# Late weights loaded later, a sum moved within the chunk, and the dense products as row tiles, in a DLRM tower kernel

**Profiler page.** How to read it: one execution, slowest core, us unless ns; L and a number is a source line. 1 busy time by engine, 2 the same in 40 slices (tenths; PEclk the granted TensorE clock), 3 DMA queues, 4 the chain that set the end, 5 groups by cost and what they waited for, 6 DMA issues and landing times.

```text
span 720.9 us, 16917 instructions
## 1 busy us (share of the span) xinstructions
PE 681.6 (95%) x3101; PEld 485.2 (67%) x3101; DVE 564.1 (78%) x1520; ACT 455.5 (63%) x1444; POOL 490.4 (68%) x428
## 2 busy tenths in 40 slices
PE   0888999999989999999989999999999999999998
PEld 0455767666766777667777777667787777777763
DVE  3566999899748989999748998799948998989800
ACT  1346667777546876777546776677637776768802
POOL 6768688868747788868737788767748555556600
PEclk9899999999999999999999999999999999999999
DMA  8512030302103030202103021211202020210000
GB/s 281 184 53 60 5 99 8 97 11 81 27 14 94 6 99 10 86 21 72 36 7 101 7 85 23 76 31 45 64 3 87 19 77 25 70 33 1 2 1 0
DMA packets 34940, 37.87 MB, mean 53 GB/s; under 512 B 18109, under 2 KB 21181, under 8 KB 34566
## 3 DMA queue, kind: packets, MB, share of 16 engines
q1 hardware_dynamic: 29702, 35.32, 15.4%
q0 software_dynamic: 5120, 1.32, 1.7%
HBM read 9.49 MB, written 0.00 MB: 13 GB/s over the span
## 4 chain that ended last, share of the span: by engine, by line
PE 74%; issue 10%; POOL 5%; DVE 5%; ACT 2%; DVEq 2%; DMA 1%; POOLq 0%; ACTq 0%
PE ps L805 49%; PE ps L771 12%; PE ps L786 5%; DVE acc L682 4%; PE ps L780 4%; POOL acc L392 3%; PE ps L871 2%; POOL emb L373 1%; POOL emb_first L367 1%; DMA emb_first<-in_tables,rows_first 1%; DVEq L269 1%; PE ps L895 1%; ACT tmp_z L514 1%; DVE x2t L651 1%; PE ps L740 1%
## 5 line engine op out<-in xcount | busy, mean ns | idle before, releaser
L392 POOL TENSOR_TENSOR acc<-acc,tmp_z 128x512 f32<-128x512 f32 x256 | 331.0, 1293 | 155.5 <-ACT tmp_z L514 141.8
L514 ACT ACTIVATE tmp_z<-ps,x0t 128x128 f32<-128x128 f32 x1024 | 292.6, 370 | 142.2 <-PE ps L805 123.6
L682 DVE SCALAR_TENSOR_TENSOR acc<-ps,x0t,acc 128x128 f32<-128x128 f32 x1152 | 327.1, 343 | 53.4 <-PE ps L805 40.4
L805 PE MATMUL ps<-k1h,x1h 128*128 128x512 f32 x640 | 309.1, 483 | 9.8 <-DVE acc L682 5.5
L805 PE MATMUL ps<-k1l,x1h 128*128 128x512 f32 x640 | 254.0, 397 | 0.0
L805 PE MATMUL ps<-k1h,x1l 128*128 128x512 f32 x640 | 253.5, 396 | 0.0
L805 PEld LDWEIGHTS ps<-k1h,x1h 128*128 128x128 f32 x640 | 120.8, 189 | 71.7 <-DVE acc L682 32.7
L373 POOL DMA_INDIRECT emb<-in_tables,rows_now x140 | 133.8, 956 | 32.2 <-issue 12.2
L805 PEld LDWEIGHTS ps<-k1l,x1h 128*128 128x128 f32 x640 | 121.4, 190 | 42.3 <-issue 19.2
L805 PEld LDWEIGHTS ps<-k1h,x1l 128*128 128x128 f32 x640 | 121.1, 189 | 29.6
L771 PE MATMUL ps<-p,k0w 120*128 120x512 f32 x224 | 118.1, 609 | 0.9 <-DVE p L624 0.9
(11 more groups left out here) (62 smaller groups left out, 187.7 us busy)
## 6 DMA issues: line engine op xcount, KB each, us to landing
v<-u SPq DMA_DIRECT2D x315, 80.0 KB
k1raw<-in_k SPq DMA_DIRECT2D x1, 2560.0 KB, 13.2
k2w<-in_k SPq DMA_DIRECT2D x1, 2560.0 KB
emb<-in_tables,rows_now POOLq DMA_INDIRECT x140
diag<-x0t SPq DMA_DIRECT2D x128, 10.0 KB
w<-in_W_top SPq DMA_DIRECT2D x1, 768.0 KB
consts<-in_consts SPq DMA_DIRECT2D x1, 564.0 KB, 4.7
w<-in_W_top SPq DMA_DIRECT2D x1, 512.0 KB
```

Of the source, the lines that this page charges most:

```text
L392: nc.gpsimd.tensor_tensor(acc[:, n % 2, ACC:, :], acc[:, n % 2, ACC:, :], tmp_z[:, (adds(k) - 1) % TMP_RING, :, :], ALU.add).then_inc(s_ad ...
L514: last_ = nc.scalar.activation(out[:, r, :], ps[:, k % BLK_BANKS, r * H:(r + 1) * H], ACT.Copy, scale=x0t[:, q % 2, n, m:m + 1])
L682: nc.vector.scalar_tensor_tensor(out=out, in0=src, scalar=factor, in1=out, op0=ALU.mult, op1=ALU.add).then_inc(s_y4, 1)
L805: mm = nc.tensor.matmul(ps[:, k % BLK_BANKS, :], x_[:, q % 2, cols], w_[:, R * b:R * (b + 1), :].rearrange("p m o -> p (m o)"), start=(i = ...
```

**Starting point.**

| what | value |
|---|---|
| time, median of 3 (lowest to highest) | 719.6 us (719.37 to 720.44) |
| profiled execution: its time / its span | 722.76 us / 720.9 us |
| TensorE matmul busy | 681.6 us (95%) |
| VectorE busy | 564.1 us (78%) |
| GpSimd busy | 490.4 us (68%) |
| ScalarE busy | 455.5 us (63%) |
| mean granted TensorE clock, share of full | 0.988 |
| first block's first matmul starts | 42.52 us |
| layer 3 of the last tile starts / ends | 691.05 / 701.05 us |

**Task.**

```python
e = stack([tbl_m[ids[:, m]] for m in range(40)], axis=1)      # 512 x 40 x 16, float32
x = e
for k in (k0, k1, k2):                    # 128x40x40, 128x128x40, 128x128x40
    x = einsum('bhd,bmd,ohm->bod', x, e, k)
    z.append(sum(x, axis=-1))             # 512 x 128 each
h = concatenate(z + [dense_ctx], axis=1)  # 512 x (384 + 16)
h = maximum(h @ W_top1 + b_top1, 0)       # 400 x 512
h = maximum(h @ W_top2 + b_top2, 0)       # 512 x 256
y = h @ W_top3                            # 256 x 1
```

**Patch.** k1 is loaded in five pieces with a semaphore each, and ACT waits for each piece. The loads of k2, W_top1, W_top2, W_top3, the biases and the dense inputs are issued behind the spreading of the first chunk's x0t, and TensorE's wait for them stands at layer 3. z1's sum of a chunk is no longer made right behind the low part of x1 but at the chunk's fifth block. In the perceptron's first layer, the 16 rows of the dense part and its weights are laid out four times at 32-row steps, so that the four products lie in four row tiles; products with z2 and z3 are parted into the first 368 columns (known before the last groups) and the last 144.

```diff
+AT_Z1 = 4
+DROWS = P // (N1 // P)
+KNOWN = (TILES - 1) * P - LAG
...
-        dense = sb("dense", [DENSE, B])
+        dense = sb("dense", [P, B])
-        w1d = sb("w1d", [DENSE, N1])
+        w1d = sb("w1d", [P, P])
...
             load(mask[:, :], "mask", s_mask)
-            load(k1raw[:, :, :], "k1", s_k1)
-            load(k2w[:, :, :], "k2", s_tail)
-            sp.dma_start(w1[:, :, :], t_["W_top1"][0:3 * P, :].rearrange("(k p) n -> p k n", p=P)
-                         ).then_inc(s_tail, 16)
-            sp.dma_start(w1d[:, :], t_["W_top1"][3 * P:3 * P + DENSE, :]).then_inc(s_tail, 16)
-            sp.dma_start(w2[:, :, :], t_["W_top2"].rearrange("(k p) n -> p k n", p=P)).then_inc(s_tail, 16)
-            load(w3[:, :], "w3", s_tail)
-            load(b1[:, :], "b1", s_tail)
-            load(b2[:, :], "b2", s_tail)
-            load(dense[:, :], "dense", s_tail)
-
+            for i in range(5):
+                m = slice(i * M // 5, (i + 1) * M // 5)
+                sp.dma_start(k1raw[:, m, :], t_["k1"][:, m, :]).then_inc(s_k1[i], 16)
...
             spread(0, BASE + 2)
             load_ids(slice(P, 2 * P), lot(0, 1))
+            load(k2w[:, :, :], "k2", s_tail)
+            sp.dma_start(w1[:, :, :], t_["W_top1"][0:3 * P, :].rearrange("(k p) n -> p k n", p=P)
+                         ).then_inc(s_tail, 16)
+            load(w1d[:, :], "w1d", s_tail)
+            sp.dma_start(w2[:, :, :], t_["W_top2"].rearrange("(k p) n -> p k n", p=P)).then_inc(s_tail, 16)
+            load(w3[:, :], "w3", s_tail)
+            load(b1[:, :], "b1", s_tail)
+            load(b2[:, :], "b2", s_tail)
+            load(dense[:, :], "dense", s_tail)
             tile_loop(sp, tile)
...
-            act.wait_ge(s_k1, 16)
             for i in range(5):
                 m = slice(i * M // 5, (i + 1) * M // 5)
+                act.wait_ge(s_k1[i], 16)
                 nc.scalar.copy(k1h[:, m, :], k1raw[:, m, :]).then_inc(s_k1h, 1)
...
-            def rest_x1(c, slot, cols):
+            def rest_x1(c, slot):
                 wait_alone(dve, s_x1h, c + (BASE + 1))
                 nc.vector.tensor_tensor(x1l[:, slot, :], ps[:, ACC1, :], x1h[:, slot, :].bitcast(F32),
                                         ALU.subtract).then_inc(s_x1l, 1)
+
+            def sum_x1(cols):
                 nc.vector.tensor_reduce(z1[:, cols], ps[:, ACC1, :].rearrange("p (b d) -> p b d", d=D),
                                         AX.X, ALU.add).then_inc(s_z1, 1)
...
+                    if s == AT_Z1:
+                        sum_x1(slice(c * (CH // D), (c + 1) * (CH // D)) if last
+                               else bass.ds(c * (CH // D), CH // D))
...
+                            pe.wait_ge(s_tail, 8 * 16)
                             pe.wait_ge(s_z3, t + BASE)
...
-            pe.wait_ge(s_tail, 8 * 16)
-
             pe.wait_ge(s_took, BASE + MISC0)
             tile_loop(pe, tile)
...
-            def top1(i, k, start=False, stop=False):
-                w, z = ((w1[:, 0, :], z1[:, :]), (w1[:, 1, :], z2[:, LAG:]), (w1[:, 2, :], z3[:, LAG:]),
-                        (w1d[:, :], dense[:, :]))[k]
-                return nc.tensor.matmul(ps[:, H1_BANKS[i], :], w[:, i * P:(i + 1) * P], z, start=start, stop=stop)
-
-            for i in range(2):
+            early, late, whole = slice(0, KNOWN), slice(KNOWN, B), slice(0, B)
+
+            def top1(i, k, cols=whole, start=False):
+                z = (z1, z2[:, LAG:], z3[:, LAG:])[k]
+                return nc.tensor.matmul(ps[:, H1_BANKS[i], cols], w1[:, k, i * P:(i + 1) * P], z[:, cols],
+                                        start=start, stop=(k == 2 and cols.stop == B))
+
+            def top1_dense(i):
+                rows = slice(i * DROWS, (i + 1) * DROWS)
+                nc.tensor.matmul(ps[:, H1_BANKS[i], :], w1d[rows, :], dense[rows, :], start=False, stop=False)
+
+            pe.wait_ge(s_z2, BASE + TILES - 1)
+            for i in range(3):
                 top1(i, 0, start=True)
-                top1(i, 3)
+            for i in range(3):
+                top1(i, 1, early)
             contract(TILES - 1, TG, BASE + TILES * TG + 1, end + 1)
-            top1(2, 0, start=True)
-            top1(2, 3)
+            for i in range(3):
+                top1(i, 2, early)
             pe.wait_ge(s_took, end + 1)
             layer3(MISC, P + LAG, range(M)).then_inc(s_misc, 1)
...
             top1(3, 0, start=True)
-            top1(3, 3)
+            for i in range(N1 // P):
+                top1_dense(i)
+            top1(3, 1, early)
             pe.wait_ge(s_z2, BASE + TILES)
             for i in range(N1 // P):
-                top1(i, 1)
+                top1(i, 1, late)
+            top1(3, 2, early)
             pe.wait_ge(s_z3, BASE + TILES)
             for i in range(N1 // P):
-                top1(i, 2, stop=True).then_inc(s_h1_ps, 1)
+                top1(i, 2, late).then_inc(s_h1_ps, 1)
```

More of the change, by code:

```diff
@@ L221, in build @@
         s_k0 = sem("s_k0")
-        s_k1 = sem("s_k1")
+        s_k1 = [sem(f"s_k1{i}") for i in range(5)]
         s_mask = sem("s_mask")
@@ L690, in tile @@
                         if s == AT_X1 + 1:
-                            rest_x1(c + 1, (q + 1) % 2, bass.ds((c + 1) * (CH // D), CH // D) if not last
-                                    else slice((c + 1) * (CH // D), (c + 2) * (CH // D)))
+                            rest_x1(c + 1, (q + 1) % 2)
                     if q % 2 == 0 and not (last and q == CHUNKS - 2):
@@ L709, in _ @@
             split2_first(1)
-            rest_x1(0, 0, slice(0, CH // D))
+            rest_x1(0, 0)
             tile_loop(dve, tile)
@@ L919, in lay_out @@
     a["base"] = np.broadcast_to(starts.reshape(HT, 1, HK), (HT, HROWS, HK)).reshape(P, HK)
-    a["dense"] = inputs["dense_ctx"].T
+    a["dense"] = np.zeros((P, B), np.float32)
+    a["w1d"] = np.zeros((P, P), np.float32)
+    for i in range(N1 // P):
+        a["dense"][i * DROWS:i * DROWS + DENSE] = inputs["dense_ctx"].T
+        a["w1d"][i * DROWS:i * DROWS + DENSE] = inputs["W_top1"][3 * P:, i * P:(i + 1) * P]
     k0 = inputs["L0_rec_k0"].transpose(1, 2, 0)
```

**Effect.** New time over old: 0.9883, so faster.

The changed kernel took 711.36 us (median of four, 709.58 to 711.96) against 719.49 us before (median of four): 8.1 us less, a ratio of 0.9883 with a 95% interval of 0.986 to 0.9907. The profiled executions differ by more, 720.9 against 710.1 us of span, because the profiled execution of before (722.76 us) was itself 3.3 us above its median.

What follows compares the result with a forecast made beforehand. TensorE was taken to bound the kernel through its 16 chunks (95% busy). From 719.6 us, less 5.5 (front), plus 1.2 (give-back), less 2.5 (tail), came 712.8 us, between 709.5 and 716.5.

Steps and rivals of the forecast that it cites:

- The two legs of the front: Ahead of the first block: gather lands at 17 to 18.5 us, k1's low part ends at about 19; first split 5.5 us sooner.
- The gather's late landing put down to the late loads: Ahead of the first block: last first gather landed 9.04 us after issue while late weights' loads (about 3.9 MB) filled DMA engines.
- The give-back of 1 to 1.5 us: Loss against the earlier start: colder TensorE after earlier warm-up, first shifts of u1 queued behind the moved loads; 1.2 in the sum.
- The tail: Products behind layer 3: 8.6 us become 5.0 to 7.5, plus 0.3 for the first ReLU; saves 0.8 to 3.3, likely 2.5.
- the term of the dense products: In the tail, the dense products together take 0.9 to 3.4 us after the change.
- z1's sum at the fifth block: In each chunk, the sum (0.7 us of DVE) only changes its place: 0.
- The case for a slower kernel: First chunk: moved loads delay v some 8 us and slow gathers, VectorE stalls, about 722 us; chance of slower 0.06.

**Why the prediction came out as it did.**

The forecast was 712.8 us, within 709.5 to 716.5; the time was 711.4. The main cause of the 8.1 us is twofold. The first block starts 5.57 us sooner, at 36.95 us instead of 42.52, because the two things its preparation waits for, the gathered rows (24.2 us before, 18.1 now) and behind them on VectorE the low parts of k1 (24.5 us before, 19.8 now), both come earlier. And the perceptron's tail is 3.5 us shorter, 33.9 us instead of 37.4. Part of the front's gain, 1.8 us in the profiles, was lost again within the first chunk. Each half was also measured alone: with the loads moved and k1 in five pieces, but the old tail, the kernel took 0.9938 of the time before (0.991 to 0.9965); with the new tail added 713.2 us instead of 717.3 on that chip.

- **The two legs of the front.** I forecast that with the loads away the gather lands at 17 to 18.5 us and that k1's low parts end at 19, so that the first difference (the gathered rows less their bf16 part) starts some 5.5 us sooner. It started at 19.73 instead of 24.77, 5.04 us sooner. That both legs are needed is shown: with the loads moved alone the first difference stayed at 24.89 us, held by the low parts, and the time was 0.9983 of before (0.9949 to 1.0016); with k1 in pieces alone it came at 21.67 us, held by the gather; with both it came at 19.79 us and the first block 5.19 us sooner.
- **The gather's late landing put down to the late loads: right for the larger part, too narrow.** The last of the first ten gathers landed 9.04 us behind its issue (which began at 15.13 us; I had read 14.83 us, where the issue of the gather before it ends), and I put all of that down to the late loads. With these loads moved alone it landed at 19.0 us instead of 24.2, 4.5 us behind its issue. But with k1 in five pieces and every late load in its old place, it landed 6.71 us behind, at 21.1 us, and the first block came at 38.85 us, 3.67 us sooner than before; with both, 18.1 to 18.7 us in all five profiles. So the form of k1's load, which I had put at nothing for the gather, has a share too. Why is argued, not shown: with k1 in pieces the packets of the plain loads were smaller, 8.19 MB in 3945 up to 34 us instead of 8.15 MB in 3022, about 2.1 KB instead of 2.7. The page "DMA: Bandwidth & Descriptors" of the Trainium skill, section "Queues, rings and completion order", says that a DMA engine alternates between queues by whole packets; a packet there is a batch of descriptors, which need not be the profile's packet. This case agrees as far as the shorter wait goes, but no run varied the packet alone.
- **The give-back of 1 to 1.5 us: 1.8 us in the profiles, and only partly for the reasons given.** I gave two reasons: a colder TensorE after the earlier warm-up, and the shifts of u1 held back behind the moved loads. Ahead of the first block TensorE was no colder: it ran at half the clock for all of 28 to 34 us before, now only between 24 and 28, and from the first difference to the first block it took 17.22 us, before 17.75. The shifts did hold VectorE for 1.6 us and TensorE for 1.2 us in one profile of the changed kernel; in its other profile a wait as long is put down to ScalarE. But with the loads moved and k1 in pieces, with the old place of z1's sum and the old tail, VectorE waited 2.5 us for the same copies, and the first chunk took only 42.8 us. A later wait there, for GpSimd's sums (5.4 us of VectorE's time before, 2.9 in that run), seems to take up such a delay. What goes with the length of the first chunk is the clock. It took 42.8 us in the four profiles that had half the clock neither in its first blocks nor at about 70 us, 43.7 before, which had it only at 72 to 76 us, and 45.5 in the three that had it at both places. These three are the two profiles of the changed kernel, and that of k1 in pieces alone, in which z1's sum has its old place; so the sum's place is not what it takes. TensorE had been idle for about 2 us before the first block in all eight, also in those that kept the full clock, and other kernels with as early a warm-up kept it. What tips it is open, and so there is luck in how near the give-back came.
- **The tail: right in its mechanism, the term of the dense products sized too high.** I gave the four dense products 0.9 to 3.4 us and the stretch behind layer 3 a gain of 0.8 to 3.3, likely 2.5. As row tiles they took 1.07 us (694.25 to 695.32), where one alone took 1.05 before, so all four ran together; the first ReLU cost 0.32 us, as forecast. The stretch went from 8.97 to 5.59 us, 3.4 us less, just over the upper end. The page "TensorE: Matmul & The Clock Gate" of the Trainium skill, section "Why this matters for your kernels", gives 3.07 times for four such tiles; here it is 4 x 1.05 / 1.07 = 3.9 times, and the measurement decides.
- **z1's sum at the fifth block: forecast 0, and 0 within what the runs resolve.** On one chip the changed kernel took 711.21 us and the one with the sum put back 711.75.
- **The case for a slower kernel,** that the moved loads hold v, the shifted copies for chunk 1, back by some 8 us and the kernel takes 722 us, did not come about: the longest wait for them was 1.6 us in the changed kernel. The first shift was issued at 39.79 us, behind the loads, before at 44.61.

**What to carry to other kernels.**

Where a start waits for two chains that end within half a microsecond of each other (here 24.2 and 24.5 us), look past the one that the chain of waits names: removing what mainly held that one brought nothing alone, and together with the edit to the other chain it brought 5.2 us. An edit meant for one chain can also move the other: k1 in pieces, meant for the low parts, also brought the gather 3 us forward. Products with few rows to contract, one behind the other, are worth laying out as row tiles: four cost what one did. And read a gain ahead of a pipeline at the first point where all engines run: here 5.6 us at the first block were 3.8 at the second chunk.

**What the runs showed of the hardware.**

The latency of a small gather depended on the bulk loads beside it. The median of the first twenty was 9.2 us with k1 as one load and the late loads behind it, 6.3 with k1 in five pieces, and 4.1 with the late loads moved and k1 as one load. With both edits it was 3.0 to 3.6 in four profiles, but 5.7 in a fifth.

The granted clock fell to half for some 3 to 4 us in the first blocks of a first chunk in three profiles of eight, although TensorE had been idle for as long (2.1 to 2.4 us) in the others. With a second such stretch at about 70 us that chunk took 45.5 us, against 42.8. A stretch of the same length at 49 to 53 us, in the kernel with z1's sum put back, cost nothing that shows: 42.8 us as well.

Executions of one kernel on one chip spread with their mean granted clock: the kernel before took 719.0 to 721.3 us at 0.995 and 723.4 to 725.3 at 0.988.

A VectorE subtraction of two SBUF operands took 0.69 us or 1.75 us, and GpSimd's add of the same moment 1.82 or 1.27 us: one of the two is drawn out. Which one goes first the recorded starts, 0.02 us apart, do not tell. The page "SBUF — State Buffer" of the Trainium skill, section "SBUF: two separate sides", describes a port pair of the two engines that one holds for a whole instruction; these rows agree with it, as the one that is drawn out ends 0.5 and 1.1 us after the other.
